# Order of the first loads, and which of TensorE's two programs stands first

**Profile.** How to read it: one execution, slowest core, us unless ns; L and a number is a source line. 1 busy time by engine, 2 the same in 40 slices (tenths; PEclk the granted TensorE clock), 3 DMA queues, 4 the chain that set the end, 5 groups by cost and what they waited for, 6 DMA issues and landing times.

```text
span 2179.9 us, 58946 instructions
## 1 busy us (share of the span) xinstructions
PE 2118.4 (97%) x19017; PEld 1957.1 (90%) x19017; DVE 1488.8 (68%) x4978; ACT 1454.6 (67%) x3038; POOL 749.2 (34%) x1024
## 2 busy tenths in 40 slices
PE   7899999999999999999999999999999999999987
PEld 6798999989999999999999999999999999999976
DVE  6677767767666666666766667666766666666654
ACT  5464667576777777666666676767777766777744
POOL 3141524334333333333333333333333333333331
PEclk9999999999999999999999999999999999999999
DMA  3140403223000000000000000000000000000000
GB/s 111 51 126 29 144 29 109 73 66 99 22 22 20 20 22 22 22 22 22 22 22 22 22 22 22 22 22 22 20 11 19 22 22 22 22 22 20 18 21 6
DMA packets 70418, 79.75 MB, mean 37 GB/s; under 512 B 7665, under 2 KB 67793, under 8 KB 70225
## 3 DMA queue, kind: packets, MB, share of 16 engines
q1 hardware_dynamic: 61008, 65.29, 10.1%
q10 hardware_dynamic: 9216, 12.59, 1.9%
HBM read 73.65 MB, written 4.19 MB: 36 GB/s over the span
## 4 chain that ended last, share of the span: by engine, by line
PE 88%; DVE 4%; issue 4%; ACT 3%; DMA 0%; ACTq 0%; POOL 0%; SPq 0%; DVEq 0%; POOLq 0%
PE OO L659 21%; PE S L618 8%; PE S L627 6%; PE F L858 5%; PE F L861 5%; PE M L714 4%; PE Y L602 4%; PE Y L564 3%; PE Y L566 3%; PE Y L565 3%; PE S L564 3%; PE S L566 2%; PE S L565 2%; PE OO L564 2%; PE OO L566 2%
## 5 line engine op out<-in xcount | busy, mean ns | idle before, releaser
L659 PE MATMUL OO<-V,Ex 128*128 128x129 f32 x4096 | 524.9, 278 | 7.8 <-issue 5.5
L659 PEld LDWEIGHTS OO<-V,Ex 128*128 128x128 f32 x4096 | 487.9, 192 | 11.8 <-issue 8.4
L1072 ACT ACTIVATE Ex<-S 128x512 f32<-128x512 f32 x512 | 298.0, 595 | 200.3 <-PE S L627 196.6
L1400 DVE SCALAR_TENSOR_TENSOR acc<-OO,rden,acc 128x128 f32<-128x128 f32 x960 | 281.7, 344 | 9.4 <-DVE rden L1389 0.3
L1383 DVE TENSOR_REDUCE negm<-Y 128x2 bf16<-128x512 f32 x256 | 176.7, 690 | 162.1 <-PE G L602 156.9
L431 POOL TENSOR_TENSOR a2l<-FF,a2h 128x512 fp32r<-128x512 f32 x120 | 153.0, 1288 | 306.3 <-ACT a2h L1235 258.4
L1377 DVE TENSOR_TENSOR yl<-Y,yh 128x512 fp32r<-128x512 f32 x256 | 175.4, 685 | 118.7 <-ACT yh L1059 118.5
L1059 ACT ACTIVATE yh<-Y 128x512 fp32r<-128x512 f32 x256 | 152.9, 597 | 55.4 <-PE Y L566 32.1
L627 PE MATMUL S<-ident_bf,negm 128*128 128x128 bf16 x2048 | 184.9, 221 | 0.0
L1214 ACT ACT_TABLE_LOAD x90 | 115.5, 1283 | 90.4 <-issue 89.3
L1383 DVE TENSOR_REDUCE negm<-G 128x2 bf16<-128x512 f32 x256 | 174.2, 681 | 0.1
(11 more groups left out here) (302 smaller groups left out, 6034.7 us busy)
## 6 DMA issues: line engine op xcount, KB each, us to landing
wgu_in<-in_wgu SPq DMA_DIRECT2D x240, 192.0 KB, 2.5
wd_in<-in_wd ACTq DMA_DIRECT2D x64, 192.0 KB, 2.4
xT_in<-in_xT SPq DMA_DIRECT2D x32, 128.0 KB, 2.0
x_res<-in_x SPq DMA_DIRECT2D x32, 128.0 KB, 2.1
out<-yout SPq DMA_DIRECT2D x32, 128.0 KB, 1.8
stage_in<-in_h SPq DMA_DIRECT2D x8, 256.0 KB, 3.1
FF<-in_qk SPq DMA_DIRECT2D x4, 256.0 KB, 4.7
stage_in<-in_vo SPq DMA_DIRECT2D x4, 256.0 KB, 6.3
```

Of the source, the lines that this page charges most:

```text
L659: ins = mm(O[j][:, tc * T:tc * T + D + 1], Ex[:, p % 2, j, c:c + P], V[:, uc, h, :], start=(uc == 0), stop=(uc == TC - 1))
L1072: act_do(Ex[:, p % 2, j, :], S[j][:], ACT.Exp, scale=SCALE).then_inc(ex_sb.sem, 1)
L1400: v.scalar_tensor_tensor(out=acc[:, tc, :], in0=O[j][:, tc * T:tc * T + D], scalar=rden[:, j, tc:tc + 1], in1=(x_res if h == 0 else acc)[: ...
```

**Starting point.**

| what | us |
| --- | --- |
| time, median of 3 runs (lowest to highest) | 2182.87 (2181.93 to 2186.76) |
| the profiled execution's own time | 2181.71 |
| its span | 2179.9 |
| TensorE busy with matmuls | 2118.4 (97%) |
| VectorE busy | 1488.8 (68%) |
| ScalarE busy | 1454.6 (67%) |
| share of TensorE in the chain that ended last | 88% |
| share of "issue" in that chain | 4% |

**Reference program.**

```python
def _L0_attn_ref(x, Q, K, VO):          # 16 heads, rank 64
    xq = jnp.einsum('btd,hrd->bthr', x, Q)
    xk = jnp.einsum('bud,hrd->buhr', x, K)
    scores = jnp.einsum('bthr,buhr->bthu', xq, xk) / sqrt(dim)
    attn = jax.nn.softmax(scores, axis=3)
    return jnp.einsum('bthu,bud,hde->bte', attn, x, VO)
...
def _L1_ffn_ref(x, w1_w, w1_s, w2_w, w2_s, h1_w, h1_s, h2_w, h2_s, w3_w, w3_s):
    h = jax.nn.silu(_tlin(x, w1_w, w1_s)) * _tlin(x, w2_w, w2_s)
    h = jax.nn.gelu(_tlin(h, h1_w, h1_s), approximate=False)
    h = jax.nn.gelu(_tlin(h, h2_w, h2_s), approximate=False)
    return _tlin(h, w3_w, w3_s)
...
x = _layernorm(x + _L0_attn_ref(...)); x = _layernorm(x + _L0_ffn_ref(...))   # 64 experts, 8 per token
x = _layernorm(x + _L1_attn_ref(...)); x = _layernorm(x + _L1_ffn_ref(...))
```

**Change tried.** The four value pieces are issued in turn with the four query/key pieces, and the input rows `x_res` after them. The two bodies of the branch change places: the program without low weights stands directly after the branch, the other behind it.

```diff
             for i in range(4):
                 w = slice(i * PIECE, (i + 1) * PIECE)
                 sp.dma_start(qk_in[:, w], A["qk"][:, w]).then_inc(qk_ld[i].sem, 16)
+                sp.dma_start(stage_in[:, i, :], A["vo"][:, w]).then_inc(vo_ld[i].sem, 16)
             sp.dma_start(x_res[:], A["x"][0].rearrange("(c p) d -> p c d", p=P)).then_inc(x_ld.sem, 16)
-            for i in range(4):
-                sp.dma_start(stage_in[:, i, :], A["vo"][:, i * PIECE:(i + 1) * PIECE]).then_inc(vo_ld[i].sem, 16)
             for name, tile in SMALL:
...
             low_on = pe.value_load(low_flag[0:1, 0:1], min_val=0, max_val=1)
-            with pe.If(low_on > 0):
+            with pe.If(low_on < 1):
+                pipeline(pe, iteration, NB)
+            with pe.Else():
                 pipeline(pe, lambda a, b, c, d, more: iteration(a, b, c, d, more, True), NB)
-            with pe.Else():
-                pipeline(pe, iteration, NB)
```

**Forecast.** TensorE, busy for 97% of the span, was taken to bound the kernel. The terms 2.3 + 3.1 + 1.0 = 6.4 us, nearly all on the chain, gave 2176.5 us, range 2173.0 to 2181.0 us.

**After the run.** Run time stayed within half a per cent, down by 0.24%.

The changed kernel takes 2176.99 us (median of 18 runs, 2175.78 to 2181.10) against 2182.83 us before (18 runs, 2179.61 to 2186.76). The ratio is 0.9976, with a 95% interval of 0.9969 to 0.9984: 5.8 us by the medians, 5.2 us by the ratio. The profiled execution took 2176.83 us, its span is 2175.1 us.

A forecast was written before the change was run, and what follows sets the result against it.

The forecast's parts named there:

- The loads, 2.3 us: At the start, ahead of the loop: value pieces loaded in turn end VectorE's last split some 3 us earlier; 2.3 us counted.
- give a part of 3 us back: At the start: ScalarE's split of the first small weight, landing hardly earlier than 13.7 us, reduces the gain to 2.3 us.
- The branch, 3.1 us less with 1.5 us left: TensorE's 4.62 us gap after the flag: mostly fetching far code; about 1.5 us for flag and branching stays, 3.1 us less.
- The clock behind the branch, 1 us given back by the shorter gap: First 16 matmuls after the gap take 3.60 us where 2.04 is usual; a shorter gap may give back about 1 us.
- The jump over the other program, now at the end: At the kernel's end: TensorE's jump over the other program comes under the last norm and store; no term in the sum.
- The strongest way to the other side: Loop code moved: 0.4 us more for branches in each of 27 rounds, 10.8 us, about 2187.3 us; chance of slower 0.03.

**Why the prediction was right, and where it was not.**

I forecast 2176.5 us, from 2.3 us at the first loads, 3.1 us at the branch and 1.0 us of clock behind it; 2176.99 us was measured, 5.8 us less than before where 6.4 were forecast. The direction and the size were right. The main cause is shown: ahead of its program, which lay behind the whole other one, TensorE stood still for 4.62 us, and a packet of instructions was fetched in that time; with the program directly behind the branch it stood still for 1.14 us, and no packet was fetched. The second part is the start, where VectorE's splits of the value weights ended 2.4 us earlier. That makes 5.9 us by the profile (3.5 + 2.4), and 5.8 us were timed, but that they lie so close is partly luck: behind the branch the profile had a lead of 8.2 us, and kept 4.8 of it. Two smaller steps missed, one on either side.

*The loads, 2.3 us: right, for a partly wrong reason.* VectorE's last split of the value weights ended 2.4 us earlier. With the loads alone exchanged the kernel took 2181.12 us against 2182.86 us, and TensorE's sum over the marks, just ahead of the branch, began at 53.38 us, as in the changed kernel, and not at 56.28. That is 2.9 us, but this point moves from one execution to the next: it lay between 54.60 and 56.66 us in four profiles with the value pieces behind the query pieces, and between 51.85 and 53.38 us in four with the pieces in turn, so that 2.3 and 2.9 us can't be told apart. I had said that ScalarE would give a part of 3 us back when it waits for the first small weight. It does wait for that weight (1.34 us), but VectorE had already lost the time to the query pieces, which come later when value pieces go between them: ScalarE waited 2.65 us for the third, and VectorE 0.86 us for ScalarE. The input rows, which also stood ahead of the value pieces, have no part in it: with them alone moved to the end, the kernel took 2182.54 us against 2182.86 us, and the first value piece still came at 9.76 us.

*The branch, 3.1 us less with 1.5 us left: right.* 3.5 us less, with 1.14 us left. I read the gap as fetching code at the far target, and the runs bear it out: with a jump over a single instruction in place of the whole other program the gap is 1.29 us, and neither there nor in the changed kernel is a packet of instructions fetched in it. The Trainium skill's page "Runtime: NRT & Kernel Launch", section "Instruction fetch mechanics", says that an engine's code is fetched ahead in 16 KiB blocks in order, and that a taken branch to a block that isn't there waits for its fetch. The traces agree: there is one packet in the gap in each of the three profiles with the jump over the whole other program (gaps of 4.62, 4.72 and 5.00 us), and none in the five others (1.14 or 1.29 us); that queue has 36 packets with 0.59 MB in the whole run, 16 KB each. The packet itself took about 1 us of one DMA engine (my estimate: 1.3% of 16 engines over 4.62 us), so most of the gap lies ahead of it and behind it, and the rows don't show what happens there.

*The clock behind the branch, 1 us given back by the shorter gap: this step failed.* The first 16 matmuls behind the gap did go from 3.60 to 2.04 us in the changed kernel's two profiles. But with the exchange of the programs alone, at the same gap of 1.14 us, they took 3.65 us at a granted clock of 0.50, and with the jump over a single instruction, behind 1.29 us, 3.43 us with the loads as before and 2.44 us with the loads in turn. A gap of this length is sometimes followed by the lower clock and sometimes not. Near the end it differs as well: two profiles of the very same changed kernel have half clock for 6.8 and 6.8 us, and for 3.35 and 10.1 us. With only the input rows moved and the branch as before, the kernel had some 14 us of half clock there, and it, too, lost 2.1 us against the kernel before in that stretch. So the 2.2 us that the changed kernel's first profile lost there, and the 1.6 us that it won behind the branch, are no property of the change that these runs could show. The Trainium skill's page "TensorE: Matmul & The Clock Gate", section "Part 1: The HAM clock gate (the "warmup" mystery)", says that the same kernel shows different numbers of slow matmuls at its start from run to run. The two profiles of the changed kernel agree: the first 12 of its matmuls on 128x512 tiles took 0.63 us or more in the one, the first 6 in the other, and the next ones 0.50 us or less.

*The jump over the other program, now at the end, under the last norm and store, for which I put nothing into the sum: this step failed.* It lies under the store, but it can hold the store up. TensorE's fetch runs while the last output is written, and the store landed after 3.7 us instead of 1.8 in one profile of the changed kernel and after 2.0 us in the other; with the programs exchanged alone it was 3.4 us. So the exchange gives back 0.2 to 2.0 us at the very end, as the fetch happens to fall. With the program for low weights left out and the loads in turn, so that there is no such jump, the store took 1.8 us, and the kernel 2175.98 us beside 2178.50 us for the changed one. Part of that 2.5 us is this wait (2.0 us in the two profiles: 4.2 against 2.2 us from VectorE's last result to the end); the rest, and how much of the 2.5 us is noise, is not shown.

So that the sum came within 0.6 us of the measured gain is luck in part: the 1.0 us for the clock, which the runs don't bear out as a gain of the change, and the 0.2 to 2.0 us that the end takes back, which I had put at nothing, are of like size and of opposite signs.

*Left open.* The loads alone took 1.7 us off the median and the exchange of the programs alone 1.6 us, both together 5.8 and 5.4 us in two sets of runs. By the ratios the gap is smaller: 0.9989 and 0.9990 for the halves, whose product is 0.9979, or 4.6 us, inside the interval of both together (0.9969 to 0.9984). So the halves may simply add. Differences of 1 to 2 us between single executions have several sources in the profiles: where the first matmuls become fast, stretches at half clock, the wait at the end, and single stalls in the loop (0.7 us for one). Of the changed kernel's 18 executions the five with a mean granted clock of 0.994 or 0.995 took 2179.31 to 2181.10 us, and the 13 with 0.996 to 0.998 took 2175.78 to 2178.15 us, so the times go with the clock. That nothing else makes the two halves worth more together is argued, not shown. The strongest way to the other side, dearer branches in the loop, did not happen: between 200 and 1100 us, through rounds of the loop, the changed kernel's lead stays between 8.2 and 8.3 us.

**What to carry to other kernels.**

When an engine chooses between two long programs, its idle time right after the choice may be a fetch of code: look in the queues' rows for a packet of instructions inside the gap, and if there is one, put the likely program directly behind the branch, or make the other one short. The jump that this moves to the end isn't free if the last store runs then: without it the store landed 1.9 us sooner than in one profile and 0.2 us sooner than in another. A single profile doesn't show what 1 or 2 us belong to: the same loads put one and the same point of the program 2 us apart in two executions. And when the start loads several inputs through one queue, issue them in the order in which they are used: what comes earlier pushes something else later, and here the third query piece became the wait.

**What the runs showed of the hardware.**

- With a single 16 KB packet of instructions fetched during it, a 128 KB store landed 1.9 us later (after 3.7 instead of 1.8 us): most of the bulk moved as fast as without the packet, at 265 to 363 GB/s, and then a rest trickled at 5 to 15 GB/s behind a standstill. That this rest waits in the DMA engine that the fetch occupies is my reading of the rows, not shown.
- The loop seems to need no fetching for TensorE: from 668 to 2040 us the queue of those 16 KB packets, which I take for TensorE's because the packet in the gap is on it, has no row in the kernel before, although one round of some 57 us holds 534 matmuls and 533 weight loads.
- ScalarE stands idle in the loop: 90.9 us of "issue" in 26 waits ahead of one line in the changed kernel, and 89.3 us in 26 before. Another queue has packets of instructions all through the loop (121 from 668 to 2040 us before), but that ScalarE waits for these is not shown. The waits stay hidden until one is longer than the others: one of 4.6 us moved TensorE by 0.7 us.
- TensorE's first matmuls became fast at another time in each execution: those on 128x512 tiles fell from 0.63 to 0.40 us between some 10 and 20 us in the eight profiles, while the granted clock reads 1.00 over the whole of that stretch.
